# Issuing the attention scores two steps ahead of the exponentials in an eight-core transformer layer

## The diff under test

The score matmuls and the masks of a step move into a function `emit_S`. It is called for steps 0 and 1 ahead of the loop, and for step j+2 right behind the exponential of step j, ahead of the P·V matmuls of step j. `s_done` keeps, for each parity, the semaphore and count that the exponential has to wait for. The `yield` moves from between the scores and the P·V matmuls to behind the P·V matmuls.

```diff
+    s_done = [("pe", 0), ("pe", 0)]
...
-        for j in range(JT):
+        def emit_S(j):
             par = j % 2
             bA, bB = SBK[par]
             gA = "pS" if par == 0 else "pS3"
...
             sm = P.c("pe")
-            diag = (j >= TT * ci)
-            dst = Pp[par]
-            ew = [("pe", sm), ("dve", st_["negm_ready"]),
-                  ("pe", st_["pp_free"][par])]
-            if diag:
+            if j >= TT * ci:
                 o = j - TT * ci
...
-                ew.append(("dve", P.c("dve")))
+                s_done[j % 2] = ("dve", P.c("dve"))
+            else:
+                s_done[j % 2] = ("pe", sm)
+
+        emit_S(0)
+        if JT > 1:
+            emit_S(1)
+        for j in range(JT):
+            par = j % 2
+            bA, bB = SBK[par]
+            gA = "pS" if par == 0 else "pS3"
+            gB = "pS2" if par == 0 else "pS4"
+            dst = Pp[par]
+            ew = [s_done[par], ("dve", st_["negm_ready"]),
+                  ("pe", st_["pp_free"][par])]
...
             setg(gB, "act", ed)
-            pv_w = [("act", ed)]
-            yield
+            if j + 2 < JT:
+                emit_S(j + 2)
             vv = Vt[:].rearrange("p (g h v) -> p g h v", g=c.GT, h=H)
             P.op("tensor", lambda e, j=j, par=par, vv=vv, h0=h0, JT=JT: e.matmul(
                 pO[0:65, 0:TC], vv[:, j, h0, :], Pp[par][:, 0:TC],
-                start=(j == 0), stop=(j == JT - 1)), waits=pv_w, inc="pe")
+                start=(j == 0), stop=(j == JT - 1)), waits=[("act", ed)],
+                inc="pe")
...
             st_["pp_free"][par] = P.c("pe")
+            yield
         pvd = P.c("pe")
```

## The computation

```python
def attn(hidden_states, basis_w, core, head_residual, v_w, v_b, o_w, o_b):
    latent = einsum('btc,rc->btr', hidden_states, basis_w)          # R = 64
    head_mats = 0.5*(core + core.T)[None]/H + (head_residual - head_residual.mean(0))
    lt  = einsum('btr,hrs->bhts', latent, head_mats)
    att = einsum('bhts,bus->bhtu', lt, latent) * (1/sqrt(R))
    att = softmax(where(causal, att, -inf))
    v = (hidden_states @ v_w.T + v_b).reshape(B, T, H, head_dim).transpose(0, 2, 1, 3)
    y = (att @ v).transpose(0, 2, 1, 3).reshape(B, T, C)
    return y @ o_w.T + o_b
def ffn(x, w1, b1, w2, b2):            # bw = mean(|w|, axis=1) * sign(w)
    h = gelu(einsum('bsd,hd->bsh', x, bw1) + b1)
    return einsum('bsh,dh->bsd', h, bw2) + b2
x = layernorm(x + attn(x, ...))
x = layernorm(x + ffn(x, ...))
```

## Baseline

| | before |
|---|---|
| time, median of 3 runs | 4758.35 us (4754.11 to 4773.53) |
| time of the profiled execution | 4755.53 us |
| span of its slowest core | 4753.7 us |
| TensorE matmul / weight load busy | 56% / 27% |
| VectorE, ScalarE, GpSimd busy | 28%, 25%, 2% |
| granted TensorE clock, mean | 0.683 |
| chain of work that ended last | PE 43%, DMA 17%, DVE 16%, ACT 15% |
| longest line of that chain | the exponential, L601, 12% |

### One profiled run, no edit

One profiled execution on the slowest core, in us unless ns is written; L12 is line 12 of the kernel. 1 busy time (PEld: TensorE's weight loads), 2 busy tenths in 40 slices (PEclk: granted clock), 3 DMA queues, 4 the chain that ended last, 5 costly groups with the idle time before them and its releaser, 6 DMA issues.

```text
span 4753.7 us, 36605 instructions; the slowest of 8 cores (4724.4 to 4753.7 us)
## 1 busy us (share of the span) xinstructions
PE 2643.2 (56%) x12698; PEld 1271.7 (27%) x12698; DVE 1326.8 (28%) x2058; ACT 1208.1 (25%) x1455; POOL 92.5 (2%) x158
## 2 busy tenths in 40 slices
PE   1111656556565565655566565656565565565467
PEld 0000323233232321312323242323132231231244
DVE  2454322331313312122343413232222312212400
ACT  0222123202232123332113022311333123243011
POOL 1010000000000000000000000000000000000000
PEclk9555777668576765655767776768666685665786
DMA  6776122112121120201222121212121120110133
GB/s 127 204 205 174 50 64 76 40 57 72 33 72 39 58 56 22 69 26 41 61 73 83 60 76 40 78 56 69 36 70 37 56 61 25 40 53 22 49 116 107
DMA packets 331546, 327.24 MB, mean 69 GB/s; under 512 B 16621, under 2 KB 304365, under 8 KB 331370
## 3 DMA queue, kind: packets, MB, share of 16 engines
q1 hardware_dynamic: 293146, 270.24, 18.7%
q0 software_dynamic: 29008, 21.11, 3.1%
q10 hardware_dynamic: 9216, 33.56, 2.5%
HBM read 310.96 MB, written 25.17 MB: 71 GB/s over the span
## 4 chain that ended last, share of the span: by engine, by line
PE 43%; DMA 17%; DVE 16%; ACT 15%; issue 6%; POOL 1%; DVEq 0%; ACTq 0%; SPq 0%; POOLq 0%
ACT Pp L601 12%; PE pF L875 9%; PE pSX L820 8%; PE pO L617 7%; DMA sw2b<-sw2scr 6%; PE pO L620 5%; DMA sw1b<-sw1scr 4%; DMA hbuf<-w2t 3%; PE pSW L577 3%; PE pSX L577 3%; DMA hbuf<-w1t 3%; PE pSW L705 3%; PE pO L509 2%; DVE bnsc L677 2%; DVE pSW L592 2%
## 5 line engine op out<-in xcount | busy, mean ns | idle before, releaser
L617 PE MATMUL pO<-Pp,Vt 128*65 128x512 bf16 x640 | 349.0, 545 | 995.8 <-ACT Pp L601 995.8
L875 PE MATMUL pF<-hbuf,sw2b 128*128 128x256 bf16 x4096 | 785.2, 359 | 187.6 <-DMA sw2b<-sw2scr 181.0
L875 PEld LDWEIGHTS pF<-hbuf,sw2b 128*128 128x128 fp8e4 x4096 | 469.6, 123 | 491.6 <-issue 350.9
L820 PE MATMUL pSX<-x2T,sw1b 128*128 128x256 bf16 x4096 | 512.6, 284 | 151.0 <-DMA sw1b<-sw1scr 128.4
L592 DVE SCALAR_TENSOR_TENSOR pSW<-pSW,masks 128x512 f32<-128x512 f32 x128 | 89.5, 699 | 1617.3 <-PE pSW L581 1475.3
L601 ACT ACTIVATE Pp<-pSX,negmc 128x1024 bf16<-128x1024 f32 x320 | 356.3, 1114 | 664.9 <-DVE pSX L596 340.9
L601 ACT ACTIVATE Pp<-pSW,negmc 128x1024 bf16<-128x1024 f32 x320 | 356.5, 1114 | 627.6 <-DVE pSW L596 351.3
L820 PEld LDWEIGHTS pSX<-x2T,sw1b 128*128 128x128 fp8e4 x4096 | 388.0, 101 | 275.8 <-issue 206.9
L617 PEld LDWEIGHTS pO<-Pp,Vt 128*65 128x65 bf16 x640 | 84.7, 132 | 1213.7 <-issue 1206.9
L620 PE MATMUL pO<-Pp,Vt 128*65 128x512 bf16 x640 | 356.8, 557 | 0.0
L836 ACT ACTIVATE hbuf<-pSX,b1c_s,al1c 128x256 bf16<-128x256 f32 x512 | 287.3, 564 | 251.5 <-PE pSX L820 251.3
(11 more groups left out here) (97 smaller groups left out, 1957.8 us busy)
## 6 DMA issues: line engine op xcount, KB each, us to landing
sw2b<-sw2scr SPq DMA_DIRECT2D x512, 256.0 KB, 2.6
sw1b<-sw1scr SPq DMA_DIRECT2D x128, 512.0 KB, 4.1
hbuf<-w1t ACTq DMA_DIRECT2D x32, 512.0 KB, 5.2
hbuf<-w1n SPq DMA_DIRECT2D x32, 512.0 KB, 5.7
xres<-hs SPq DMA_DIRECT2D x32, 512.0 KB, 3.9
hbuf<-w2n SPq DMA_DIRECT2D x32, 512.0 KB, 5.3
hbuf<-w2t ACTq DMA_DIRECT2D x32, 512.0 KB, 5.0
out<-outb SPq DMA_DIRECT2D x32, 512.0 KB, 2.7
```

What stands on the lines that cost most here:

```text
L617: P.op("tensor", lambda e, j=j, par=par, vv=vv, h0=h0, JT=JT: e.matmul(pO[0:65, 0:TC], vv[:, j, h0, :], Pp[par][:, 0:TC], start=(j == 0), ...
L820: bank=bank, toff=toff: e.matmul(bank[:, 0:HF], sw1b[par][:, k, 128 * cl:128 * cl + 128], x2T[:, k, toff:toff + HF], start=(k == 0), stop= ...
L875: stp=stp: e.matmul(bank[:, boff:boff + HF], sw2b[par][:, hcl, 128 * dc:128 * dc + 128], hbuf[:, hc, :], start=stt, stop=stp),
```

## Timing with the edit

Faster: a run takes 20.0% less time than it did.

| | before | after |
|---|---|---|
| time, median | 4758.4 us (10 runs) | 3804.62 us (9 runs) |
| ratio, 95% interval | | 0.8002 [0.7979, 0.8025] |
| span of the slowest core in the profiled execution | 4753.7 us | 3807.1 us |
| TensorE matmul busy | 2643.2 us | 2294.4 us |
| TensorE idle until the exponential ended | 995.8 us | 382.9 us |

The kernel is 954 us faster (4758.4 less 3804.6). The ratio is one of means, without one run after (3850.1 us) in which four cores ran at a lower granted clock, 0.74 to 0.75. The span of the profiled execution shrank by 947 us, and two rows of the table nearly make that up: 613 us less idle time behind the exponential, and 349 us less busy time for the same matmuls. The other waits moved by about 15 us the other way.

A forecast was written before the change was run, and what follows sets the result against it. The prediction took the kernel, where the change acts, as bound by a round trip between TensorE and ScalarE. Saving 670 us of idle time and 150 us by the clock, 820 us together, gave 3940 us, range 3790 to 4090.

The forecast's parts named there:

- first chunk: First 620 us, paced by weight preparation: holds 154.1 us of the idle time, of which the forecast took no saving.
- a round trip: TensorE and ScalarE wait on each other: TensorE idles 1.39 us before P·V off the diagonal, 2.79 us on it.
- The idle term: TensorE's wait for the exponential: of 842 us behind the first 620 us, 170 us remain, saving 670 us.
- A step off the diagonal: Steps off the diagonal: each costs the larger of ScalarE's 1.11 us and TensorE's own 1.57 us or 0.91 us.
- A step on the diagonal: Two diagonal steps share a chain of scores, masks and two exponentials, about 4.4 us, or 2.2 us a step.
- The clock term: TensorE granted its upper clock more often: about half of up to 0.46 us on some 600 steps, 150 us.
- The sum: Whole kernel: 670 us from idle time plus 150 us from the clock, 820 us saved.
- The way in which it could have ended slower: Scores j+2 ahead of P·V j: if TensorE's queue is held, the round trip returns elsewhere, 4790 us; slower 0.02.

## Looking back

### Why the prediction was right, and where its terms were off

**The main cause, shown.** The time fell from 4758 to 3805 us because TensorE no longer waits out each exponential: it does scores, P·V and filler while ScalarE works on the next exponential. TensorE's idle time behind the exponential fell from 995.8 to 382.9 us, and a step got shorter: from 2.80 to 1.51 us off the diagonal, from 4.20 to 1.89 us on it (means, first chunk left out). When each exponential of the changed kernel was made to wait for the P·V of the step before, the kernel took 4411 us (0.9241 of before) and that idle time was 765 us. A step off the diagonal was then back at 2.79 us, but one on the diagonal took 2.56 us. So of the 20% gained, 12.4 points come from the exponential running beside TensorE's work, and 7.6 points from taking the masks out of the chain on the diagonal. Both figures contain what the clock gave back with them.

**That it was a round trip, not a busy engine: right.** No engine was over 56% busy before. Where the chain was cut, time followed almost one for one: 613 us of idle time and 349 us of busy time went, and the span lost 947 us.

**The idle term, predicted at 670 us: 613 us.** The first chunk kept 145 of its 154 us, as forecast: there ScalarE, which takes its work in program order, waits 256 us in all for weights to arrive (131.0 and 125.4 us), and exponentials stand behind such waits (at 458.13 us in the trace after, one starts 3.7 us after its masks ended). Behind it 238 us stayed (382.9 less 145.0), where 170 us were allowed. They lie where the forecast put them: 141 us in steps on the diagonal, 71 us at the starts of pairs, and only 26 us elsewhere off the diagonal, where TensorE idles 0.48 us before scores that a filler has delayed.

**A step off the diagonal, predicted at the larger of ScalarE's 1.11 us and TensorE's own 0.91 or 1.57 us: 1.51 us on average.** At the upper clock three steps with one filler took 4.05 us in the trace, 1.35 us each, so neither engine alone set the pace there. The forecast's bound held neither the filler nor the small waits that it causes.

**A step on the diagonal, predicted at 2.2 us: 1.89 us on average, 1.6 us in a stretch at the upper clock.** The forecast put two exponentials into the chain that two such steps share. The trace has one: scores, masks and one exponential made 3.22 us for two steps, and the other exponential ran beside them. This error was on the safe side.

**The clock term, predicted at 150 us: this is the term that was mis-sized.** The forecast took half of 0.46 us on some 600 steps of scores and P·V, and gave the fillers no price of their own. TensorE's busy time fell by 349 us: 139 us in the fillers (785.2 to 645.9), 179 us in scores and P·V (890 to 712 us in which at least one of them ran), the rest in small groups. More of the same matmuls ran at the upper clock: 72% of the first P·V matmuls took 0.5 us or longer before, 28% after. A step's own matmuls took 1.57 us at the lower and 0.91 us at the upper level (steps of 2.96 and 2.30 us before, less 1.39 us of idle time); 44% of 640 steps at that difference give 186 us, an estimate that is close to the 179 us measured. A control shows that the clock can do this alone: the kernel before with useless matmuls in TensorE's idle time took 4535 us, 0.9507 of before, with the granted clock up from 0.68 to 0.80 and the first P·V matmul down from 545 to 423 ns. No run separates the clock from the overlap in the changed kernel itself; the 349 us are its busy time.

**The sum came close partly by luck.** It was 820 us. With 57 us less for the idle time, 199 us more for the busy time and 15 us for other waits it gives the 947 us by which the span shrank: two of the errors went opposite ways.

The Trainium skill has a pattern like this one: its page "TensorE: Matmul & The Clock Gate", section "A second HAM failure mode: psum-queue depth-cycling", tells of a TensorE that idles briefly between groups of matmuls so often that its clock swings between half and full rate. This trace agrees: in the kernel before, the same 512-column matmul took 0.38 us at 2131.52 us and 0.61 us at 2133.82 us, with 1.39 us idle before each.

**The way in which it could have ended slower: it did not happen.** The scores j+2 do stand ahead of P·V j and wait for the exponential j, and part of the idle time did move there (274 us before scores, 109 us before P·V). But P·V j waits for the same exponential, so the scores hold it up only by their own 0.3 us at the upper clock (1707.87 to 1708.19 in the trace after); the exponential of step j+2, released by P·V j, then shows gaps of 0.18 to 0.63 us. Nor did the moved filler carry the gain: the kernel before with only the filler moved took 5201 us (one run), because the filler then no longer hid the wait: all 640 steps waited, 1331 us in all. In the changed kernel the filler runs beside an exponential even in its new place (1708.65 and 1708.91 in the trace after).

### What to carry to other kernels

When two engines hand one tile back and forth and both are half idle, look for the step whose input could be made one or two steps earlier, and price the change by the idle time in that wait alone, less the stretches that something else paces. Work that is issued ahead leaves the chain only if it doesn't stand in a queue behind what still waits: with the exponential held back, the scores were two steps ahead in the program and yet in the chain (2.79 us a step, 2.80 before). Then add the clock: where TensorE's gaps closed, more of its matmuls ran at the upper level, fillers included, and in this kernel the shorter busy time was over a third of the gain. A filler placed in a wait already hides part of it, so count only the steps without one.

### What the runs showed of the hardware

Useless work made the kernel faster. With 1470 more matmuls in the waits, read by nobody, the kernel before went from 4767 to 4535 us, its mean granted clock from 0.68 to 0.80. The surplus matmuls ran mostly at the upper level (median 379 ns for 512 columns), and the real matmuls around them gained more than they lost to them: a step off the diagonal went from 2.80 to 2.44 us on average, with the same chain of exponential, P·V and scores.
